# Another place for half a batch, and other engines and shapes for the first small loads

**Profiler page.** The page is one execution under the profiler, slowest core; times in us unless marked ns, Lnnn a source line. Parts: engine busy times, 40 slices in busy tenths (PEclk is TensorE's granted clock), DMA queues, the critical chain, the costliest instruction groups (busy, mean ns, idle before and its releaser), DMA issues.

```text
span 1277.1 us, 31757 instructions
## 1 busy us (share of the span) xinstructions
PE 1209.5 (95%) x13240; PEld 752.0 (59%) x13240; DVE 789.7 (62%) x1055; ACT 497.6 (39%) x776; POOL 493.9 (39%) x476
## 2 busy tenths in 40 slices
PE   4999999999999799976899999999999999999995
PEld 2566566656665699976855455555554545555542
DVE  5787877687768678786554544555445454454544
ACT  1444444444444579951324233242332424324220
POOL 6877777777777545552301030110301111011000
PEclk9999999999999999998899999999999999999998
DMA  9988988887889468837368999999999999999998
GB/s 365 346 329 341 346 304 346 330 346 302 348 327 287 86 111 143 141 48 236 101 230 340 415 430 425 424 426 420 430 425 427 422 421 430 426 426 422 426 426 371
DMA packets 150862, 426.00 MB, mean 334 GB/s; under 512 B 98624, under 2 KB 98752, under 8 KB 134896
## 3 DMA queue, kind: packets, MB, share of 16 engines
q1 hardware_dynamic: 139280, 288.71, 61.4%
q0 software_dynamic: 11488, 135.88, 25.9%
HBM read 290.35 MB, written 134.22 MB: 332 GB/s over the span
## 4 chain that ended last, share of the span: by engine, by line
PE 47%; DMA 3%; DVE 0%; DVEq 0%; issue 0%; ACT 0%; POOL 0%
PE ps L1398 34%; PE ps L1383 11%; PE ps L480 2%; DMA right_mem<-x 2%; DMA out<-right_mem 1%; DVE right_mem L1462 0%; DVEq L1320 0%; ACT work_mem L1425 0%; POOL right_mem L1354 0%
## 5 line engine op out<-in xcount | busy, mean ns | idle before, releaser
L1398 PE MATMUL ps<-work_mem,ct 128*128 128x512 f32 x1024 | 477.3, 605 | 5.5 <-DVE right_mem L1462 2.9
L1014 DVE BATCH_NORM_STATS2 right_mem<-work_mem 128x512 f32 (+1 forms) x512 | 307.0, 680 | 104.5 <-DMA work_mem<-x 104.0
L1398 PEld LDWEIGHTS ps<-work_mem,ct 128*128 128x128 f32 x1024 | 181.9, 189 | 195.2 <-issue 142.1
L1462 DVE TENSOR_TENSOR right_mem<-ps,right_mem 128x1024 f32<-128x1024 f32 x128 | 156.4, 1224 | 225.0 <-PE ps L1398 158.9
L1425 ACT COPY work_mem<-ps 128x512 f32<-128x512 f32 x248 | 133.5, 588 | 356.5 <-PE ps L1383 356.5
L693 PE MATMUL ps<-work_mem,ct 128*32 128x512 f32 x1024 | 248.0, 605 | 0.0
L1462 DVE TENSOR_TENSOR left_mem<-ps,left_mem 128x1024 f32<-128x1024 f32 x128 | 156.7, 1225 | 91.3 <-PE ps L1398 86.9
L1383 PEld LDWEIGHTS ps<-ct,work_mem 64*128 64x128 f32 x2048 | 126.8, 191 | 93.0 <-issue 92.8
L507 POOL TENSOR_TENSOR right_mem<-work_mem 128x1024 f32<-128x1024 f32 x64 | 153.2, 2394 | 67.6 <-PE ps L701 44.1
L507 POOL TENSOR_TENSOR ct<-work_mem 128x1024 f32<-128x1024 f32 x64 | 153.4, 2397 | 36.1 <-PE ps L701 36.0
L1383 PE MATMUL ps<-ct,work_mem 64*128 64x128 f32 x2048 | 150.1, 288 | 1.6 <-PEq L493 1.6
(11 more groups left out here) (140 smaller groups left out, 1133.2 us busy)
## 6 DMA issues: line engine op xcount, KB each, us to landing
work_mem<-x SPq DMA_DIRECT2D x128, 1024.0 KB, 9.0
out<-right_mem SPq DMA_DIRECT2D x31, 2048.0 KB, 13.3
left_mem<-x POOLq DMA_DIRECT2D x30, 2048.0 KB, 14.7
out<-left_mem SPq DMA_DIRECT2D x30, 2048.0 KB, 15.3
right_mem<-x POOLq DMA_DIRECT2D x29, 2048.0 KB, 14.7
work_mem<-w SPq DMA_DIRECT2D x64, 256.0 KB, 4.6
left_mem<-x POOLq DMA_DIRECT2D x8, 512.0 KB, 7.0
right_mem<-x POOLq DMA_DIRECT2D x8, 512.0 KB, 8.6
```

The source lines that it names most:

```text
L1014: last = nc.vector.bn_stats(bn[:, 4 * i + 2 * k + wh, 6 * g:6 * g + 6], xr[:, 2 * wh:2 * wh + 2, :, CG * g:CG * g + CG])
L1398: last = nc.tensor.matmul(bank(2 * (e % 2) + d), bh[:, P * t:P * t + P], uu[:, 1024 * j + 512 * d:1024 * j + 512 * d + 512], start=True, s ...
L1462: nc.vector.tensor_tensor(piece, bank(2 * (e % 2), 2), piece, ALU.add).then_inc(y_taken[e % 2], 1)
```

**Old kernel.**

| what | before |
|---|---|
| time, median of 3 runs | 1280.06 us (1279.88 to 1280.24) |
| the profiled execution: time, span | 1278.91 us, 1277.1 us |
| TensorE busy | 1209.5 us (95% of the span) |
| VectorE, ScalarE, GpSimd busy | 789.7, 497.6, 493.9 us |
| DMA, mean over the span | 334 GB/s |
| the chain that ended last | TensorE 47%, DMA 3% of the span |

**Task.**

```python
x = x + conv0(gn(x), w1, w2)     # 2D real FFT over height and width, 32 x 32 low modes
                                 # (two blocks) mixed over channels by w1, w2, inverse FFT
x = x + conv1(gn(x), w_re, w_im, idx0, idx1)
                                 # the same with the modes that idx0, idx1 list (a disc)
# gn: 16 groups of 2 channels, mean and variance over height, width and group
# idx0, idx1: 415 modes (int32 each)
```

**Modification.** Batch 1's first half gets a third place, in `spec_mem`, which holds no results yet; the places of the two halves of batch 0 are exchanged. SyncE asks for that half when the first half of batch 0's second load is there, and no longer waits for a measure. From batch 2 on the two places are used as before. ScalarE, not GpSimd, asks for the constants and the mode lists, after its fourth save. The lists lie as 83 x 5 on 83 partitions; VectorE sums the squared differences by partition, and TensorE adds them up with the batch means. Some semaphores are merged. Hunks on names alone are left out.

```diff
@@ -81,6 +81,11 @@
     rows = list(range(R_DISC + 1)) + list(range(-R_DISC, 0))
     return np.array([[kx % H for kx in rows for _ in range(disc_len(kx))],
                      [ky for kx in rows for ky in range(disc_len(kx))]], np.float32).reshape(1, 2 * MODES)
+
+
+MC = 5
+MP = MODES // MC
+assert MP * MC == MODES and MP <= 128
 
 
 def general_constants():
@@ -217,20 +222,30 @@
         spec_b = spec_mem[:, :].rearrange("p (b n) -> p b n", b=B)
 
 
-        xr = work_mem[:, :].rearrange("p (s w c) -> p s w c", s=4, c=C)
-        x_flat = work_mem[:, :].rearrange("p (s n) -> p s n", s=4)
+        x_place = [work_mem[:, 0:8192], work_mem[:, 8192:16384], spec_mem[:, 4096:12288]]
+
+        def place_of(b, wh):
+
+            return (1 - wh, (2, 1)[wh], wh)[min(b, 2)]
+
+        def loads_of(place, b, first):
+
+            return (1 if first == 0 else b, b + 1)[place]
+
+        xr = [m.rearrange("p (t w c) -> p t w c", t=2, c=C) for m in x_place]
+        x_flat = [m.rearrange("p (t n) -> p t n", t=2) for m in x_place]
         z = left_mem[:, :].rearrange("p (k c v w) -> p k c v w", k=2, c=C, v=2)
         z_flat = left_mem[:, :].rearrange("p (k c n) -> p k c n", k=2, c=C)
         zt = right_mem[:, 3072:7168].rearrange("p (g f c) -> p g f c", g=4, c=C)
         zt_flat = right_mem[:, 3072:7168].rearrange("p (n c) -> p n c", c=C)
         late, z0_at = CONST["gp0"][0], CONST["ident"][0] - P
         z0 = ct[:, z0_at:z0_at + P].rearrange("p (r c) -> p r c", c=C)
-        x_fold = work_mem[:, :].rearrange("p (s j m n) -> p s j m n", s=4, j=2, m=4)
-        x_half = work_mem[:, :].rearrange("p (s j h n) -> p s j h n", s=4, j=2, h=2)
+        x_fold = [m.rearrange("p (t j m n) -> p t j m n", t=2, j=2, m=4) for m in x_place]
+        x_half = [m.rearrange("p (t j h n) -> p t j h n", t=2, j=2, h=2) for m in x_place]
         folded = [m.rearrange("p (j n) -> p j n", j=2) for m in (right_mem[:, 7168:8192], ct[:, late:late + 1024])]
         spread_w = stage_mem[:, :]
         bn = right_mem[:, 0:2 * B * NG * 6].rearrange("p (u n) -> p u n", u=2 * B)
-        mode_list, mode_disc = [spec_mem[:, 12288 + 2048 * k:12288 + 2048 * k + 2 * MODES] for k in range(2)]
+        mode_list, mode_disc = [spec_mem[0:MP, 12288 + 2 * MC * k:12288 + 2 * MC * k + 2 * MC] for k in range(2)]
         fh = cst("fh").rearrange("p (k f) -> p k f", k=3)
         hot = cst("hot")
         fw = cst("fw").rearrange("p (j n) -> p j n", j=2)
...
@@ -303,7 +319,8 @@
         consts_in = sem("consts_in")
         modes_in = sem("modes_in")
         late_in = sem("late_in")
-        x_in = [sem(f"x_in{n}") for n in range(8)]
+        x_in = [[sem(f"x_in{place}_{n}") for n in range(4)] for place in range(2)]
+        x_extra_in = [sem(f"x_extra_in{half}") for half in range(2)]
         fold_made = [sem(f"fold_made{n}") for n in range(2)]
         x_measured = [sem(f"x_measured{n}") for n in range(2)]
         z_ready = [sem(f"z_ready{n}") for n in range(2)]
...
@@ -399,6 +413,14 @@
             eng.wait_ge(dve_step, chain[0])
 
 
+        def wait_half(eng, place, half, b, first):
+
+            if place == 2:
+                eng.wait_ge(x_extra_in[half], 32)
+                return
+            for t in range(2):
+                eng.wait_ge(x_in[place][2 * t + half], 16 * loads_of(place, b, first))
+
         x_p = x.rearrange("b (t p) (v w) c -> b v t p (w c)", p=P, w=P)
         pairs = B // 2
         w_dram = [w.rearrange("i o x n -> x i o n") for w in (w1, w2)]
...
@@ -494,36 +516,33 @@
 
             @block.gpsimd
             def _(pool):
-                def fold(b, step, first=False):
+                def fold(b, step, first):
+
 
 
                     wh, m = step // 4, step % 4
                     bk, before = step % 2, step // 2
+                    place = place_of(first, wh)
                     if m % 2 == 0:
-                        for t in range(2):
-                            pool.wait_ge(x_in[2 * (2 * wh + t) + m // 2], 16 * (b + 1))
-                    if not first or before > 0:
+                        wait_half(pool, place, m // 2, b, first)
+                    if first > 0 or before > 0:
                         pool.wait_ge(z_ready[bk], 4 * b + before)
-                    nc.gpsimd.tensor_tensor(folded[bk], x_fold[:, 2 * wh, :, m, :], x_fold[:, 2 * wh + 1, :, m, :],
+                    nc.gpsimd.tensor_tensor(folded[bk], x_fold[place][:, 0, :, m, :], x_fold[place][:, 1, :, m, :],
                                             ALU.add).then_inc(fold_made[bk], 1)
 
                 nc.gpsimd.memset(spread_w[64:128, 0:C], 0.0).then_inc(sw_clear, 1)
                 pool.wait_ge(sw_clear, 1)
                 nc.gpsimd.memset(ct[:, z0_at:z0_at + P], 0.0).then_inc(sw_clear, 1)
+                nc.gpsimd.memset(mode_sum, 0.0).then_inc(sw_clear, 1)
                 for step in range(4):
-                    fold(0, step, True)
-                n = CONST["fw"][0]
-                pool.dma_start(ct[:, n:late], const[:, n:late]).then_inc(consts_in, 16)
-                n = CONST["ident"][0]
-                pool.dma_start(ct[:, n:], const[:, n:]).then_inc(consts_in, 16)
-                pool.dma_start(mode_list[:, 0:MODES].bitcast(I32), idx0.partition_broadcast(P)).then_inc(modes_in, 16)
-                pool.dma_start(mode_list[:, MODES:].bitcast(I32), idx1.partition_broadcast(P)).then_inc(modes_in, 16)
-                pool.dma_start(mode_disc, disc.rearrange("u n -> (u n)").partition_broadcast(P)).then_inc(modes_in, 16)
+                    fold(0, step, 0)
                 for step in range(4, 8):
-                    fold(0, step, True)
-                with pool.Fori(1, B) as b:
+                    fold(0, step, 0)
+                for step in range(8):
+                    fold(1, step, 1)
+                with pool.Fori(2, B) as b:
                     for step in range(8):
-                        fold(b, step)
+                        fold(b, step, 2)
 
                 for bk in range(2):
                     pool.wait_ge(z_ready[bk], 4 * B)
@@ -629,22 +648,31 @@
                 n = CONST["fw"][0]
                 sp.dma_start(ct[:, 0:n], const[:, 0:n]).then_inc(basis_in, 16)
 
-                def load(b, wh):
+                def load(b, wh, first):
+
+                    place = place_of(first, wh)
                     for half in range(2):
                         for t in range(2):
-                            s = 2 * wh + t
-                            sp.dma_start(x_half[:, s, :, half, :],
+                            sp.dma_start(x_half[place][:, t, :, half, :],
                                          x_p[b, wh, t].rearrange("p (j h n) -> p j h n", j=2, h=2)[:, :, half, :]
-                                         ).then_inc(x_in[2 * s + half], 16)
+                                         ).then_inc(x_extra_in[half] if place == 2 else x_in[place][2 * t + half], 16)
 
                 for wh in range(2):
-                    load(0, wh)
-                with sp.Fori(1, B) as b:
+                    load(0, wh, 0)
+                for half in range(2):
+                    wait_half(sp, place_of(0, 1), half, 0, 0)
+                    if half == 0:
+                        load(1, 0, 1)
+
+                sp.wait_ge(z_ready[1], 2)
+                sp.wait_ge(x_measured[0], 1)
+                load(1, 1, 1)
+                with sp.Fori(2, B) as b:
                     for wh in range(2):
 
                         sp.wait_ge(z_ready[1], 4 * b - 2 + 2 * wh)
                         sp.wait_ge(x_measured[wh], b)
-                        load(b, wh)
+                        load(b, wh, 2)
                 sp.wait_ge(z_ready[1], 4 * B - 2)
                 sp.wait_ge(x_measured[0], B)
                 for half in range(2):
@@ -691,7 +719,7 @@
                                 nc.tensor.matmul(bank(bk)[64 * j:64 * j + C], fh[:, 0, :], folded[bk][:, j, :],
                                                  start=True, stop=True)
                             nc.tensor.matmul(bank(bk)[64 * j + C:64 * j + 2 * C], fh[:, 1 + t, :],
-                                             x_flat[:, 2 * wh + t, at:at + 512], start=(t == 0), stop=(t == 1))
+                                             x_flat[place_of(b, wh)][:, t, at:at + 512], start=(t == 0), stop=(t == 1))
 
                     if step == 0 and b > 0:
                         pe.wait_ge(z0_saved, 2 * b)
@@ -791,7 +819,8 @@
                             for k in range(2 * CG):
                                 last = nc.tensor.matmul(mean_bank, cst("ones"), bn_mean[:, k // CG::2, k % CG::CG],
                                                         start=(k == 0), stop=(k == 2 * CG - 1))
-                            last.then_inc(means_summed, 1)
+                            last = nc.tensor.matmul(mode_bank, cst("ones"), mode_sum, start=True, stop=True)
+                            last.then_inc(stats_summed, 1)
                         if b > 0:
```

(70 more changed lines are left out.)

**After the run.** The kernel now needs 1.0% more time.

The change made the kernel slower: 1293.30 us, median of 4 runs (1292.10 to 1294.39), against 1280.07 us before; the ratio is 1.0102, 95% interval 1.0089 to 1.0115. That is 13.2 us more, where 4.2 us less had been forecast.

What follows compares the result with a forecast made beforehand. It took TensorE, once fed, to pace the stage reading x, so only its start could gain: 3.9 + 0.5 - 0.2 = 4.2 us, giving 1275.9 us, range 1274.0 to 1278.2 us.

Steps and rivals of the forecast that it cites:

- 4.2 us less: Whole kernel: 3.9 us from the earlier fold, plus 0.5 for a later load, less 0.2 for the statistics' new link.
- rid of its five asks: Stage that reads x: GpSimd, without its five asks, ends the first batch's folds near 29.5 us, not in the way.
- 0.85 MB, some 2 us: Transfers before the second batch's first fold: the mode lists took about 0.85 MB, some 2 us at 412 GB/s.
- the way to the other side that it named: Rival: second batch's transfers and constants delay the first's last quarter, longer statistics chain costs; 1282 us, chance of slower 0.05.
- The mechanism forecast: Start of the stage reading x: one queue without a gap lets the second batch's first fold start earlier, moving TensorE's stretch.
- not 3.9: Second batch's first fold: starts at about 30.4 us instead of 34.31, 3.9 us earlier.
- 21.4 had been worked out: From first load at 9.02 us to that fold: four 2.1 MB quarters and 0.4 MB constants at 412 GB/s, 21.4 us.
- two shares that add up, one from the gap and one from the lists: Wait before the second batch's first fold: mode lists took some 2 us, the rest is the gap between asks.
- TensorE does set the pace of the stage: Stage that reads x: TensorE, once fed, is busy for the whole slice from 40 us on; at the start it waits.
- as forecast (29.5): First batch: GpSimd, without its asks, ends its folds near 29.5 us.
- the 0.5 us forecast for the later load: Fold at 85.05 us, held 3.05 us by a late load: load comes in time, TensorE regains only about 0.5 us.

**Why the prediction was wrong.**

**The main cause.** With the change ScalarE stands for 20.17 us at its asks for the mode lists, from 22.9 to 43.04 us; its next save is late, TensorE waits 17.0 us for it, and the second batch starts 13.39 us late, at 47.70 and not 34.31 us. The kernel is 13.2 us slower. With the same pieces asked for in the same place, but split by rows into 80 + 3 partitions, the hold fell to 3.66 us and the kernel took 1277.35 us, against 1280.94 us for the kernel before on that chip (ratio 0.9961, 0.9948 to 0.9974).

**The step that failed.** The prediction had it that GpSimd, "rid of its five asks", would no longer be in the way, and gave the five asks no price on ScalarE, to which they were moved. It counted the lists by bytes: 0.85 MB, some 2 us, before, and no term for them after. So it took a small transfer for a cheap one, and the way to the other side that it named, 1282 us by shared transfers and a longer chain of statistics, did not have ScalarE in it. ScalarE's saves are in the loop of TensorE's banks, so an ask that stands stops the stage; and the mode lists had become 332 pieces of 20 bytes. In the change's trace they move at 26 in 4 us while x runs beside them with 426 packets, 26.6 for each of 16 engines: one piece for each packet of x, on one engine. Spread over more engines the same pieces went at 220 in 4 us. The counts of packets fit this: with 83 rows the three asks made 3 packets more than pieces, with the rows split 57, one for each engine of each ask if these are 1, 16 and 3.

The Trainium skill, "DMA: Bandwidth & Descriptors", section "Why a DMA increments its semaphore by 16 and not by 1", says that a DMA runs on the largest number of engines, up to 16, that divides the outermost dimension (that is not 1) of both sides, and gives 127 partitions as a case of one engine. By that rule 83, a prime, gets one engine and 80 gets 16; the runs agree with it, 26 against 220 packets in 4 us. The same page of the Trainium skill, section "Queues, rings and completion order", says that an engine takes turns between the queues, packet by packet; the 26 against 26.6 agree.

**What it took.** Two things are shown to have been needed, since with either undone the 13 us went away: pieces on one engine (all lists split: 1277.35 us), and x without a gap just then (without the third place: 1280.36 us, against 1280.94 us before on that chip). The second is a matter of a moment: without the third place but with one ask more the kernel took 1289.50 us. Without the third place pieces crept just as slowly once x was back, 26 in 4 us, but ScalarE had made its asks by then and went on; it was the standing ask that cost, not the late lists. With the lists asked for by GpSimd the loss went too (1280.99 us), but that does not show what the asking engine alone is worth: the pieces then went over another queue, 63 packets in 2 us beside x, and GpSimd, on which the stage waits as well, spent 3.8 us at the asks. The same asks on ScalarE behind its eighth save were not tried.

**How long the hold lasts.** Splitting the disc's list alone, half of the pieces, gave back nothing: 1293.60 us, hold 19.94 us. The last asks stood behind the two index lists that were left on one engine. At 26 pieces in 4 us, 83 pieces, one list, take 12.8 us, near the 14.10 us of the change and the 13.77 us of this kernel; and in both the hold ended when the packets still to come were those of the second index list and the disc's (251 were left where these lists make 251, and 271 where they make 269, counting one packet beyond the pieces for each ask and engine), so when the first index list was through. That an ask stands until the list two ahead of it is through is a reading of these numbers, not shown: in the kernel with one ask more and no third place an ask was over with some 20 packets of the first list to go. How many pieces an engine's queue takes before an ask stands stays open.

**The gain, without the hold.** The mechanism forecast was there, and smaller: with the lists split the second batch's first fold started at 31.94 us, 2.4 us earlier and not 3.9, and the steady stretch ran 2.96 us earlier (4.2 forecast); by the medians on that chip the kernel gained 3.6 us. The short term is the load: in that execution the first load came 0.46 us later than before, and from there to the fold it took 22.46 us, where 21.4 had been worked out. The forecast took the gain for two shares that add up, one from the gap and one from the lists. They do not add. The third place alone gave 1.0002: GpSimd was busy until 34.25 us with folds that its asks had made late, and the load, with the constants and the long lists still beside it, came at 34.64 us. The lists moved away without the third place gave 0.9998, since then the load, at 34.13 us, was the last to come. Two limits lay at almost the same moment, GpSimd's folds at 33.6 us before and the load at 34.31 us, and both had to move.

**What was right.** TensorE does set the pace of the stage: the late start of 13.39 us was still 13.00 us at its end, 384 us later. GpSimd, without its asks, ended the first batch's folds at 29.46 us with the change, as forecast (29.5). And the 0.5 us forecast for the later load that had held a fold at 85.05 us fit: with the lists split the gain grew from 2.37 to 2.96 us.

**What to carry to other kernels.**

An ask for a transfer is an instruction of the engine that makes it: before moving it to an engine on which the inner loop waits, see what lies on that engine's queue and how long the ask can stand. Look at how the rows of a small transfer divide over the DMA engines; here 83 rows cost more than 80 + 3. When two things end at almost the same moment, price the change by the one that stays.

**What the runs showed of the hardware.**

That an ask can hold ScalarE for 14 us for 3.2 KB was not expected; SyncE's asks of 1 MB each were eight in 4.61 us at the start of the same execution. The same three list asks on GpSimd took 1.25 and 2.58 us of its time, more than its three asks with 128 copies had taken before (0.54 us each), though they moved 6.4 KB and not 0.85 MB.

After its 17 us without work TensorE came back at the lower clock, 1.2 GHz. The windows of the changed kernel, 36 to 48 us:

```profile
36.00:43.00 7.00, 0.00 (x0) 0.00 (x0) 5.79 (x10) 0.00 (x0) 0.00 (x0) 0.50 1.03 408
43.00:48.00 5.00, 4.23 (x32) 2.40 (x36) 4.38 (x8) 1.49 (x3) 0.30 (x1) 0.50 0.47 176
```

The granted clock is 0.50 of 2.4 GHz while TensorE stands and for the 5 us after. A matmul of 128x512 took 1.06 us there; with the lists split, at a granted clock of 1.00, one of the same step took 0.59 us:

```profile
44.59 1.06 PE L719 MATMUL ps<-right_mem,ct 128*32 128x512 f32 x1
```

```profile
28.20 0.59 PE L719 MATMUL ps<-right_mem,ct 128*32 128x512 f32 x1
```

TensorE's seventh step, the one that had to wait, took 3.82 us from its first matmul to ScalarE's save (43.77 to 47.59 us), and 2.10 us with the lists split (27.77 to 29.87 us). So, as an estimate from these two traces, about 1.7 us of the 13 us came from the clock.
